# A metaformer block on one core: LayerNorm factors applied to the products of W instead of its input

**Profile.** The page is one execution under the profiler, slowest core; times in us unless marked ns, Lnnn a source line. Parts: engine busy times, 40 slices in busy tenths (PEclk is TensorE's granted clock), DMA queues, the critical chain, the costliest instruction groups (busy, mean ns, idle before and its releaser), DMA issues.

```text
span 471.4 us, 7104 instructions
## 1 busy us (share of the span) xinstructions
PE 361.6 (77%) x2409; PEld 279.3 (59%) x2409; DVE 345.7 (73%) x946; ACT 263.7 (56%) x530; POOL 234.0 (50%) x276
## 2 busy tenths in 40 slices
PE   0169999998948998899961956867777488999970
PEld 0169986884528998788861843433334135766970
DVE  3698512888969573999948477777778837899992
ACT  0778762620135874556511305989888797899200
POOL 1399960000027957999210567777666985300000
PEclk9979999999997999999995885998898979999995
DMA  8999896789140002999977000000000000000698
GB/s 214 264 295 309 234 296 180 163 233 424 81 179 2 1 1 24 118 129 143 126 93 87 2 0 0 3 0 0 0 1 1 0 0 1 0 3 0 188 287 243
DMA packets 60696, 50.97 MB, mean 108 GB/s; under 512 B 4513, under 2 KB 54097, under 8 KB 59633
## 3 DMA queue, kind: packets, MB, share of 16 engines
q1 hardware_dynamic: 40928, 41.79, 30.4%
q0 software_dynamic: 16512, 8.39, 14.6%
q10 hardware_dynamic: 3216, 0.30, 0.6%
HBM read 30.45 MB, written 16.88 MB: 100 GB/s over the span
## 4 chain that ended last, share of the span: by engine, by line
PE 34%; DVE 29%; POOL 19%; ACT 6%; issue 5%; ACTq 3%; DMA 1%; SPq 0%; POOLq 0%; DVEq 0%
PE PS L644 31%; POOL BIG L583 8%; DVE BIG L1300 4%; DVE SML L1193 4%; DVE BIG L1474 3%; POOL BIG L623 3%; DVE BIG L1548 2%; POOL BIG L618 2%; PE PS L648 2%; DVE SML L1488 2%; POOL BIG L602 2%; ACTq L1000 2%; ACT BIG L1118 2%; ACT SML L390 2%; DMA BIG<-xn_rows 1%
## 5 line engine op out<-in xcount | busy, mean ns | idle before, releaser
L644 PE MATMUL PS<-CST,BIG 128*128 128x128 f32 (+6 forms) x994 | 129.5, 324 | 22.5 <-ACT BIG L1014 9.4
L644 PEld LDWEIGHTS PS<-CST,BIG 128*128 128x128 f32 (+1 forms) x994 | 114.4, 202 | 41.9 <-issue 11.9
L648 PE MATMUL PS<-CST,BIG 128*128 128x128 f32 (+1 forms) x326 | 54.6, 314 | 47.7 <-ACT SML L390 22.8
L648 PEld LDWEIGHTS PS<-CST,BIG 128*128 128x128 f32 (+1 forms) x326 | 43.9, 194 | 71.8 <-issue 52.3
L596 POOL COPY BIG<-BIG 128x512 f32<-128x512 f32 x24 | 30.5, 1328 | 74.4 <-DMA BIG<-xn_rows 71.3
L1193 DVE BATCH_NORM_STATS2 SML<-BIG 128x6 f32<-128x128 f32 x256 | 53.4, 279 | 6.3 <-DMA BIG<-in_x 5.0
L618 POOL TENSOR_TENSOR BIG<-BIG,SML 128x512 f32<-128x512 f32 x32 | 33.2, 1038 | 45.9 <-DVE SML L1213 28.0
L644 PE MATMUL PS<-BIG 128*128 128x128 f32 (+2 forms) x450 | 53.5, 368 | 2.6 <-DVE BIG L1300 2.1
L390 ACT ACTIVATE BIG<-PS 128x512 f32<-128x512 f32 (+3 forms) x59 | 33.2, 572 | 33.5 <-PE PS L644 26.5
L644 PE MATMUL PS<-BIG,SML 128*128 128x256 f32 (+4 forms) x230 | 48.9, 415 | 0.0
L644 PEld LDWEIGHTS PS<-BIG 128*128 128x128 f32 (+2 forms) x450 | 40.6, 168 | 13.1 <-issue 8.2
(11 more groups left out here) (209 smaller groups left out, 516.0 us busy)
## 6 DMA issues: line engine op xcount, KB each, us to landing
xn_rows<-BIG SPq DMA_DIRECT2D x8, 1024.0 KB, 7.7
BIG<-xn_rows SPq DMA_DIRECT2D x8, 1024.0 KB, 9.3
BIG<-in_x POOLq DMA_DIRECT2D x8, 1024.0 KB, 11.0
out_x<-BIG SPq DMA_DIRECT2D x32, 256.0 KB, 3.6
BIG<-wy_rows SPq DMA_DIRECT2D x16, 192.0 KB, 5.4
BIG<-BIG SPq DMA_DIRECT2D x16, 192.0 KB, 4.0
BIG<-in_L_conv_mixer_w SPq DMA_DIRECT2D x2, 544.0 KB, 7.4
CST<-in_const SPq DMA_DIRECT2D x1, 547.5 KB, 8.7
```

The costliest lines, as they stand in the source:

```text
L644: return pe.matmul(o, l, rhs, start=start, stop=stop, **k)
L648: return pe.matmul(o, i, ident[0:n, 0:n], is_transpose=True, start=True, stop=True)
```

**Timings so far.**

| what | value |
|---|---|
| median of 3 runs | 474.27 us (474.26 to 479.56) |
| the profiled execution's own time, its span | 473.51 us, 471.4 us |
| busy: PE, DVE, ACT, POOL | 361.6, 345.7, 263.7, 234.0 us |
| the loop's GpSimd work of a group: L618, L623 | 1038 ns, 1267 ns |
| GpSimd resumes after its pauses | 283.57, 295.26, ..., 334.22, 347.24, 360.27 us |
| last statistics end, L1492 begins | 391.00 us |
| window 334 to 347 us: busy PE, DVE, ACT, POOL | 9.59, 10.31, 11.40, 8.95 us of 13; granted clock 0.87 |
| the same, windows of 12 us from 398 to 434 | PE 12.00, DVE 11.05 to 12.00; granted clock 1.00 |
| a group's scaling on ScalarE (L1118) | 482 ns for each 128 x 128 image |
| moments of a chunk on VectorE (L1202 to L1206), beside a pausing GpSimd at 343.15 and a working one at 367.99 | 0.7 us, 3.8 us |
| VectorE's sums in the recurrence (L1505) | 484 to 491 ns |
| landing of a transfer of 68 KB into BIG, of 1024 KB from BIG to xn_rows | 2.7 us, 7.7 us |
| W, V, gamma and beta have landed; VectorE ends the first moments and takes the next block | 12.0 us; 12.3 us, 12.99 us |

**Computes.**

```python
x = x + conv_ref(_ln_c(x), ...)      # spectral convolutions, attention, mixers; float32
t = x.reshape(4, 32 * 128, 128)      # (B, H*W, C): channels are the last axis, 128
t = t + ffn_ref(_ln_t(t), W, V, gamma, beta)

def _ln_t(v, eps=1e-5):
    m, s = mean(v, -1), var(v, -1)
    return (v - m) / sqrt(s + eps)
# ffn_ref: Wx = x @ W.T, batch-normalised with gamma and beta over all rows,
# then the scan y = sigmoid(Wx_t + y @ V.T)
```

**Modification.** W is centred once at the start (its mean over the inputs is subtracted). The transposes read a0 as it is, and the products of W come out unscaled. The reciprocal roots of a chunk, 128 x 16, go from SBUF to DRAM (64 KB) and back as a broadcast to all 128 partitions (1024 KB), into the chunk's part of m1, which is free by then. VectorE multiplies the product in PSUM by them and writes wx with a sum; ScalarE squares wx around a pivot with a sum, its output going over the used factors. The batch statistics come from these sums. ScalarE's move to ln_w now writes contiguously and reads with a stride. GpSimd's pauses wait for the variances (root_of), and its g0 additions start behind the last of these; 11 instead of 24 groups come ahead of the recurrence. The last four products of W go to four further banks of PSUM.

```diff
-LAG_LN, LAG_TR, LAG_MV, LAG_W, LAG_WX, LAG_BN = 6, 7, 8, 9, 10, 12
+LAG_TR, LAG_MV, LAG_W, LAG_WX, LAG_SQ = 6, 7, 8, 9, 10
-G0_EARLY, WARM = 24, 4
+G0_EARLY, WARM = 11, 4
+ROOTS_1 = XC + 6
...
+        row_scale = BIG1[:, :].rearrange("d (c h t) -> d c h t", c=XC, t=XR)
+        def w_bank(g):
+            return 2 + g % 2 if g < G4 - 4 else 8 - G4 + g
+        def scale_of(g):
+            return row_scale[:, g // 4, :, 4 * (g % 4):4 * (g % 4) + 4]
...
         def move_lnw(e, n):
-            return copy(e, ln_w[:, n % 2].rearrange("w (h t) -> w t h", t=4),
-                        bank(n % 2).rearrange("w (t h) -> w t h", t=4))
+            return copy(e, ln_w[:, n % 2].rearrange("w (h t) -> w h t", t=4),
+                        bank(n % 2).rearrange("w (t h) -> w h t", t=4))
...
+            for c in range(XC):
+                sp.wait_ge(S("ln2_coef"), c + 1)
+                sp.dma_start(rs_rows[c], ln_r[:, XR * c:XR * c + XR]).then_inc(S("rs_out"), 16)
+                sp.wait_ge(S("rs_out"), 16 * (c + 1))
+                sp.dma_start(row_scale[:, c].rearrange("d h t -> d (h t)"),
+                             flat(rs_rows[c]).to_broadcast([128, H * XR])).then_inc(S("rs_in"), 16)
...
# GpSimd
-                    pool.wait_ge(S("ln2_coef"), (i - 3) // 4)
+                    pool.wait_ge(S("root_of"), ROOTS_1 + (i - 3) // 4)
...
             pool.wait_ge(S("g0"), 1)
+            pool.wait_ge(S("root_of"), ROOTS_1 + XC)
             for g in range(G4):
-                pool.wait_ge(S("ln2_act"), g + 1)
-                pool.wait_ge(S("ln2_dve"), LN2_DVE[g])
+                pool.wait_ge(S("lnw_filled"), g + 1)
...
# TensorE
-                    pe.wait_ge(S("ln2_act"), g + 1)
-                    if LN2_ACT[g % 2] < 4:
-                        pe.wait_ge(S("ln2_dve"), LN2_DVE[g])
+                    pe.wait_ge(S("x1"), 2 * (g // 2) + 2)
...
-                        last = tr(PS[:, g % 2, 128 * j:128 * j + 128], m1[:, 4 * g + j, :])
+                        last = tr(PS[:, g % 2, 128 * j:128 * j + 128], a0[:, 4 * g + j, :])
...
-                    if g >= 2:
+                    if g >= G4 - 4:
+                        pe.wait_ge(S("x1"), G4)
+                    elif g >= 2:
                         pe.wait_ge(S("wx"), g - 1)
-                    mm(bank(2 + g % 2), w_t, ln_w[:, g % 2]).then_inc(S("wx_filled"), 1)
+                    mm(bank(w_bank(g)), w_t, ln_w[:, g % 2]).then_inc(S("wx_filled"), 1)
...
# ScalarE
-                g = i - LAG_LN
-                if 0 <= g < G4:
-                    act.wait_ge(S("ln2_coef"), g // 4 + 1)
-                    for n in range(4 * g, 4 * g + LN2_ACT[g % 2]):
-                        last = act.activation(m1[:, n, :], a0[:, n, :], ACT.Identity,
-                                              scale=ln_r[:, n:n + 1], bias=ln_b[:, n:n + 1])
-                    last.then_inc(S("ln2_act"), 1)
...
-                g = i - LAG_WX
+                g = i - LAG_SQ
                 if g >= 0:
-                    act.wait_ge(S("wx_filled"), g + 1)
-                    act.activation(wx(g), bank(2 + g % 2).rearrange("d (h t) -> d h t", t=4),
-                                   ACT.Copy).then_inc(S("wx"), 1)
+                    act.wait_ge(S("pivot"), 1)
+                    act.wait_ge(S("wx"), g + 1)
+                    act.activation(scale_of(g), wx(g), ACT.Square, bias=s("npiv"),
+                                   accum_out=bn_sq[:, g:g + 1]).then_inc(S("bn"), 1)
...
# VectorE
+            dve.wait_ge(S("ffn_in"), 16 * 4)
+            link(dve.tensor_reduce(s("wm"), w_t, AX.X, ALU.add))
+            link(TS(s("wm"), s("wm"), 1.0 / W, None, ALU.mult))
+            TS(w_t, w_t, s("wm"), None, ALU.subtract).then_inc(S("w_centred"), 1)
...
-                    for n in range(4 * g + LN2_ACT[g % 2], 4 * g + 4):
-                        last = TS(m1[:, n, :], a0[:, n, :], ln_r[:, n:n + 1], ln_b[:, n:n + 1], ALU.mult, ALU.add)
...
+                if i % 4 == 1 and 0 <= i // 4 - 1 < XC:
...
+                    dve.reciprocal(rs, rs).then_inc(S("ln2_coef"), 1)
+                g = i - LAG_WX
                 if g >= 0:
-                    dve.wait_ge(S("wx"), g + 1)
-                    dve.bn_stats(bn_st[:, g, :], wx(g)).then_inc(S("bn"), 1)
-                if i % 4 == 1 and 0 <= i // 4 - 1 < XC:
-                    ln_coefs(i // 4 - 1, "ln2_coef")
+                    dve.wait_ge(S("wx_filled"), g + 1)
+                    if g % 4 == 0:
+                        dve.wait_ge(S("rs_in"), 16 * (g // 4 + 1))
+                    STT(wx(g), bank(w_bank(g)).rearrange("d (h t) -> d h t", t=4), 1.0, scale_of(g),
+                        ALU.mult, ALU.mult, accum_out=bn_sum[:, g:g + 1]).then_inc(S("wx"), 1)
...
-            link(dve.bn_aggr(sc[:, 60:62], bn_st.rearrange("d g c -> d (g c)")))
+            dve.tensor_reduce(sc[:, 60:61], bn_sum, AX.X, ALU.add)
+            link(dve.tensor_reduce(sc[:, 61:62], bn_sq, AX.X, ALU.add))
+            link(TS(sc[:, 60:61], sc[:, 60:61], 1.0 / (NT * H), None, ALU.mult))
+            link(TT(s("x0"), sc[:, 60:61], s("npiv"), ALU.add))
+            link(TT(s("x0"), s("x0"), s("x0"), ALU.mult))
+            link(STT(sc[:, 61:62], sc[:, 61:62], 1.0 / (NT * H), s("x0"), ALU.mult, ALU.subtract))
```

More of the change, by code:

```diff
@@ L58 @@
 LN_ACT_N = [4 * c - LN_POOL_N[c] for c in range(XC + 1)]
-LN2_ACT = (4, 3)
 LAG_P2, LAG_M2 = 5, 7
@@ L311, in metaformer @@
         ln_tmp = SML[:, 2496:2624].rearrange("p (k v) -> p k v", v=16)
-        bn_st = SML[:, 1984:2176].rearrange("p (g c) -> p g c", c=6)
+        bn_sum = SML[:, 1984:1984 + G4]
+        bn_sq = SML[:, 2016:2016 + G4]
         scn = {}
@@ L334, in metaformer @@
         wy_rows = nc.dram_tensor("wy_rows", [NH, 3 * MW * MH], F32).ap()
+        rs_rows = nc.dram_tensor("rs_rows", [XC, H, XR], F32).ap()
         xn_tok = nc.dram_tensor("xn_rows", [NT, H, W], F32).ap()
@@ L350, in metaformer @@
         modes_ps = PS[:, 4:6, :].rearrange("t a n -> t (a n)")
-        LN2_DVE = np.cumsum([LN2_ACT[g % 2] < 4 for g in range(G4)]).tolist()
         P2_N = [min(P2_T, NT - P2_T * g) for g in range((NT + P2_T - 1) // P2_T)]
@@ L660, in _ @@
             pe.wait_ge(S("ffn_in"), 16 * 4)
+            pe.wait_ge(S("w_centred"), 1)
             pe.wait_ge(S("qk_c"), 1)
@@ L1107, in _ @@
             empty(act, "ta2", 0, 8, move_ta(ta2, 0))
-            for i in range(G4 + LAG_WX):
+            for i in range(G4 + LAG_SQ):
                 if i % 4 == 1 and 0 <= i // 4 - 1 < XC:
@@ L1465, in _ @@
             empty(dve, "ta2", 0, 8, move_ta(ta2, 0))
-            for i in range(G4 + LAG_BN):
+            assert roots[0] == ROOTS_1
+            for i in range(G4 + LAG_WX):
                 g = i - 1
@@ L1479, in _ @@
                         ln_rows(g // 4, a0, four_at(g % 4))
-                g = i - LAG_LN
-                if 0 <= g < G4 and LN2_ACT[g % 2] < 4:
-                    for n in range(4 * g + LN2_ACT[g % 2], 4 * g + 4):
-                        last = TS(m1[:, n, :], a0[:, n, :], ln_r[:, n:n + 1], ln_b[:, n:n + 1], ALU.mult, ALU.add)
-                    last.then_inc(S("ln2_dve"), 1)
-                g = i - LAG_BN
-                if g >= 0:
-                    dve.wait_ge(S("wx"), g + 1)
-                    dve.bn_stats(bn_st[:, g, :], wx(g)).then_inc(S("bn"), 1)
-                if i % 4 == 1 and 0 <= i // 4 - 1 < XC:
-                    ln_coefs(i // 4 - 1, "ln2_coef")
+                if i % 4 == 1 and 0 <= i // 4 - 1 < XC:
+                    c = i // 4 - 1
+                    roots[0] += 1
+                    dve.wait_ge(S("root"), roots[0])
+                    rs = ln_r[:, XR * c:XR * c + XR]
+                    dve.reciprocal(rs, rs).then_inc(S("ln2_coef"), 1)
+                g = i - LAG_WX
+                if g >= 0:
+                    dve.wait_ge(S("wx_filled"), g + 1)
[3 more added lines that the diff above has]
+                        ALU.mult, ALU.mult, accum_out=bn_sum[:, g:g + 1]).then_inc(S("wx"), 1)
+                    if g == 0:
+                        dve.wait_ge(S("wx"), 1)
+                        TS(s("npiv"), bn_sum[:, 0:1], -1.0 / (4 * H), None, ALU.mult).then_inc(S("pivot"), 1)
             dve.memset(start_b[:, 0, 0:NT:TB], 0.0)
             dve.wait_ge(S("bn"), G4)
-            link(dve.bn_aggr(sc[:, 60:62], bn_st.rearrange("d g c -> d (g c)")))
+            dve.tensor_reduce(sc[:, 60:61], bn_sum, AX.X, ALU.add)
[4 more added lines that the diff above has]
+            link(STT(sc[:, 61:62], sc[:, 61:62], 1.0 / (NT * H), s("x0"), ALU.mult, ALU.subtract))
             inv_root(s("bs"), sc[:, 61:62], EPS, s("gamma"))
```

**Forecast.** VectorE, GpSimd and TensorE were to meet near 11 us a round: 281.7 us, six rounds to 348, last variances 357.5, factors through DRAM 368.6, plus 3.7 and 0.6: loop end 373 against 391, so 456 us, range 447 to 467.

**Effect.** The kernel now needs 6.9% less time.

The changed kernel takes 442.6 us (442.06 to 443.37) against 474.3 us: a ratio of 0.9307, 95% interval 0.927 to 0.9344. It is 31.7 us faster; 18 were forecast.

A forecast was written before the change was run, and what follows sets the result against it.

The forecast's parts named there:

- the loop was forecast to end at about 373 us: End of the loop where the second LayerNorm is fused with W: 373 us against 391.
- A round of 11 us: In the loop, VectorE, GpSimd and TensorE all meet near 11 us per four groups, against 13.0 before.
- TensorE at a dipping clock: In the loop, TensorE has 9 us of work a round at full clock; its granted clock dips to 0.87.
- The multiply out of PSUM: On VectorE in the loop, it replaces the statistics of 0.68 us at some 0.75 us.
- 10.4 us for the way through DRAM: Factors' way through DRAM, 2.7 + 7.7 us by the table's transfers of like size.
- the stretch behind the last variances: From 357.5 us: 0.7 + 10.4 to 368.6, then 3.7 for four products and last square, 0.6 for the reduction: 373.
- The first resumption: GpSimd's first pause in the loop ends at about 281.7 us instead of 283.6.
- The way through DRAM is hidden in the rounds and bare once at the end: In the loop a whole round barely hides the 10.4 us; behind the last variances they show in full.
- The strongest way to a slower kernel: DRAM way of 13.6 us sets the round: loop end near 396, 480 us in all; slower by over 2% 0.07.
- Centring W: At the kernel's start, W's centring falls into a wait.
- the recurrence keeps its length: Behind the loop, the recurrence stays as long, as its VectorE sums hardly vary with GpSimd busy.
- The longer reduction of the batch statistics: Behind the loop's last products, the reduction adds 0.6 us.

**Why the prediction was wrong in size.**

The forecast was 456 us with a range of 447 to 467; 442.6 came. Faster was right, and so was the order of events, but the loop was forecast to end at about 373 us and ended at 359.7.

**The cause of the gain.** Two things together made the round of four groups shorter. Before, GpSimd stood 4.08 us a round until VectorE had the second LayerNorm's factors, and VectorE then waited for GpSimd's sums; a round took 13.0 us. Ending the pause at the variances, with nothing else changed in the old kernel, gave 11.15 us for each of the last three rounds on average, and 462.0 us against 475.3 beside it: 13.3 us. The rest of the change without the earlier end of the pause gave rounds of 11.9 us and 454.8 us, 20.5 less than the old kernel. Both together gave rounds of 9.6 us and 442.6: putting the pause back into the new kernel cost 12.2 us. So each part works without the other, and the two gains nearly add up.

The other 18 to 19 us (from 462.0 to 442.6, or from a ratio to the old kernel of 0.969 to one of 0.9307) come with the rest of the change, chiefly with the factors' move onto W's products, which takes work off ScalarE. In the traces 5.8 us of it lie in the six rounds and 13.9 behind them. In the old kernel with the earlier pause ScalarE was busy 33.44 of 33.44 us over three rounds and 31.85 of the 33.71 us from GpSimd's last resumption to the loop's end; in the changed kernel a round holds 5.7 us of ScalarE, and that last stretch is 19.8 us. What of ScalarE's work matters is read from these windows; its parts were not tried alone. The scaling is the larger part, but ScalarE's move of the transposed images also fell from 1075 to 593 ns. By an estimate from these figures that alone would take 1.9 us off the 11.15 us of a round and bring ScalarE under 9.6, so within the rounds the move's new access pattern is a rival that no run separates from the scaling.

**A round of 11 us: the step that failed most.** It was added up from VectorE (9 us, 1 for the moments, 0.3 to 0.9 for the reciprocal: 10.3 to 10.9), and TensorE at a dipping clock was to meet it near 11. Measured were 9.60 us: six rounds took 57.6 us instead of the 66.3 in the sum (281.7 to 348), and that is 8.7 us of the 13.4 us by which the forecast was too high. VectorE's work was sized too large: where GpSimd was through with the loop, in the kernel without pauses, VectorE's round took 9.28 us. The multiply out of PSUM was put at 0.75 us and takes 664 ns, and the next instruction starts 0.60 us after it, so that a group costs 2.10 us instead of 2.25. The reciprocal takes 0.23 us with GpSimd working beside it. TensorE's clock doesn't set the round: the first two new rounds, at a granted clock of 0.77 and 0.64, took 9.58 and 9.61 us like the later ones at 1.00, and the old rounds took 13.03 us at 0.87 and at 1.00 alike.

The forecast also left out what closes a round. A round is GpSimd's eight operations (8.96 us) plus 0.64 us for the three last small operations of the moments; VectorE is busy 9.36 of 9.60, but part of that is its first moment standing until GpSimd stops: 0.55 us, 1.36 us in the first round and 0.22 us when GpSimd is idle. That first round, with its first moment of 1.36 us and VectorE busy only 7.84 us, was as long as the others (282.30 to 291.88, 9.58 us). But VectorE is only 0.3 us behind GpSimd in the later ones, so a faster GpSimd alone would gain little.

**10.4 us for the way through DRAM: mis-sized.** It was taken from a 68 KB load (2.7 us) and a 1024 KB store among other traffic (7.7 us). The first was chosen because the factors of a chunk were taken for 64 KB; 128 x 16 float32 are 8 KB, as the transfer's row shows. Measured were 1.4 us for the store and 4.6 us for the broadcast, and 6.1 us from the store's issue (349.90) to the first multiply that waited for it (355.97). Of the stretch behind the last variances, 14.8 us in the sum and 10.6 measured (349.1 to 359.7), it makes up the whole 4.2 us of difference. An estimate by the Trainium skill, page "SBUF — State Buffer", section "The DMA setup-cost knee (why "@ 1 MiB" ≠ asymptote)", would be about 2 us plus 1 MiB at 436 GB/s, 4.4 us for the broadcast; this trace, with 4.6 us, agrees. The 8 KB store, at 1.4 us, landed in less than those 2 us of fixed cost, and the measurement decides.

**What held.** The first resumption was forecast at 281.7 us and came at 282.30. The way through DRAM is hidden in the rounds and bare once at the end: with the store done three times over, five of six rounds kept their length and the loop took 3.8 us more in the trace. The strongest way to a slower kernel, a way of 13.6 us that sets the round, did not come: the way is 6.1 us and a round 9.6. Centring W fits into a wait at the start (VectorE takes its next statistics at 13.07 us instead of 12.99), and the recurrence keeps its length although GpSimd works beside it for longer: 42 us of it hold 199 matmuls in both kernels.

**A term too many.** The longer reduction of the batch statistics was put at 0.6 us. Its six small operations take 1.1 us (359.73 to 360.81), as long as the one aggregate before (1.06), so it costs nothing. The four extra banks, counted inside the end of the loop, are worth 0.8 us in the trace (20.62 against 19.83 us) and 0.5 us in the times, inside the interval.

**What to carry to other kernels.**

When two engines wait for each other once a round, write the round down as a loop of both and ask which event each really needs: here GpSimd's pause had to last only until VectorE's moments, its small operations with two inputs in SBUF, were over, not until the factors were there. Then look at the engine that was hidden behind that loop, since moving the wait alone stops there (at 11.15 us a round, with ScalarE never idle). And keep a pause whose purpose is to let the other engine in: GpSimd's pauses look like lost time and taking them out cost 50 us.

**What the runs showed of the hardware.**

A VectorE operation with both inputs in SBUF can stand far longer than one GpSimd instruction: with GpSimd's pauses left out of the new kernel it took 54.41 us for 128 x 32 elements, while 49 of GpSimd's operations went by, about 1.1 us apart. It need not: in the old kernel the last chunk's four such operations took 0.85 to 1.07 us each beside 24 of GpSimd's additions, 1.04 us each with no idle time between them, and so they did with the pause ended earlier. In the first case GpSimd alternates a multiplication and an addition that reads its result, in the second it only adds; whether that is the reason is not shown. VectorE's operations with one input in PSUM and one in SBUF kept 0.66 to 0.68 us beside the loop's GpSimd work, and so did its row statistics of one input (281 ns). The Trainium skill, page "SBUF — State Buffer", sections "Who interferes with whom" and "Summary: rules for kernel authors", has it that a VectorE instruction with two SBUF inputs contends with a GpSimd instruction that reads SBUF, that the second one to issue blocks until the first finishes, and that a VectorE instruction with at most one SBUF input, outside the modes that use both port pairs, doesn't contend. The traces agree on which operations are held, and beside the 24 additions also on how long. Without the pauses they differ: the operation did not get in between two GpSimd instructions of 1.03 and 1.25 us, and the measurement decides.

TensorE's granted clock moved with no edit near it: with the store done three times over, its mean was 0.79 of full speed from 171 to 191 us and 0.75 from 191 to 201, so part of both stretches ran at the lower of its two levels; the changed kernel has 1.00 in both, with the same code there. From 171 to 191 us TensorE was busy 19.2 us for 136 matmuls, against 18.4 us for 164, and the loop was reached 5.2 us later. A difference of this size ahead of the edit has to be taken out before two runs are compared.
